# Four reorderings around the seam of two attention phases: context keys split ahead of the layer norm, output seeds between the turns, both softmaxes in another order

## The chip, the cores and the metric

The kernel runs on the 8 cores of one Trainium2 chip. Each core computes half of the queries of one of four sequences, with no exchange between cores, so the metric is the time of the slowest core in device microseconds (us). Each core has TensorE (PE, matmuls, with its weight loads PEld), ScalarE (ACT), VectorE (DVE), GpSimd (POOL) and SyncE (SP, here only the DMA queue). Each engine runs its own list of instructions in order; semaphores join them.

## The reference

One decoder layer on x (4 x 512 x 512), float32:

```python
x = layernorm(x + attn(x))          # latent attention, 16 heads of 128
x = layernorm(x + xattn(x, ctx))    # cross attention, 16 heads of 32, 64 context keys (48 + 16, two softmaxes)
x = layernorm(x + ffn(x))           # 8 experts, 6 routed, 2 shared

# attn:  q = rms(x Wqa) Wqb;  c, k_pe = split(x Wkva);  k, v = rms(c) Wkvb;  rope on q_pe, k_pe
#        out = softmax(q k^T / sqrt(128)) v Wo
# xattn: q = LN(x Wq + bq) per head; k = LN(ctx Wk + bk) per head; v = ctx Wv + bv
#        out = (softmax(q k_main^T) v_main + softmax(q k_dca^T) v_dca) Wo + bo
```

## The kernel before, in words

Every float32 matrix is split in a rounded high part (`_hi`, float32r) and the rest (`_lo`), and a product is three float32r matmuls (hi hi, lo hi, hi lo). The high part is a copy on ScalarE, the rest is a subtraction on VectorE or GpSimd that reads the source and the high part.

The program has three blocks of instructions, one after the other: `attention_phase`, `cross_phase`, `ffn_phase`. At the end of a block all engines meet before any of them starts the next one.

**Attention.** The own 256 queries are two tiles of 128 (t = 0, 1), and the 16 heads are 16 periods (n = 0 to 15), written out by hand for each engine; heads come in pairs j that share weights. In period n TensorE turns the probabilities of head n and computes the scores of head n + 1 tile by tile, then the output product of head n - 2 (`output`, L493), the values of head n - 1 (`values`, L483), and weighs the latents with the probabilities of head n (`weigh`, L472). VectorE takes row maxima (L937), inverts the sums and scales the exponentials to probabilities (L942, L949), and takes the low parts pT_lo (L954), o_lo (L964) and ol_lo (L959). ScalarE does the exponentials (`softmax(n + 1, t)`, L713, an ACTIVATE with a read of its accumulator behind it), the high parts pT_hi (L720), o_hi (L734), ol_hi (L728), and the high parts of the weights: `split_vo(j, part)` (L702) rounds one half (128 x 640) of the value and output weights of a pair. The first half is rounded in an odd period, the second in the even period behind it, in ScalarE's `period(n)` between `keep_values(n - 1)` and `softmax(n + 1, 1)`. GpSimd waits for both halves and takes the low part of all 1280 columns (L1120); behind it in its queue stand the low part of the next query and key weights (L1115), the rotation of the queries (L238 to L250), and in some periods a quarter of the cross query weights (L1156). On VectorE `less_means` (L1016, L1018) stands at the end of periods 4, 6, 8, 10 and 12: it takes each head's mean out of the context keys (period 4) or of a quarter of the cross query weights (periods 6 to 12). L1018 reads and writes SBUF only. The low part of pT of the next period stands behind it.

At the end of the block the context keys are turned (L528), rounded by ScalarE (kT, xkT_hi, L807), and VectorE takes their low part xkT_lo (L1075), as the last instruction of its block, behind the layer norm (L1059 to L1072). GpSimd spreads both parts over the heads (L1176, kb_hi then kb_lo), as the last instructions of its block. TensorE fills with eight matmuls (L591) and turns the two normed tiles (L603).

**Cross attention.** TensorE fills (L1324), projects the queries, and turns them (L1292). For four groups d of four heads it opens the scores with the bias (`open_scores`, L1302), adds the scores (`scores`, L1265), turns the probabilities (`turn_probs`, L1334), multiplies them with the values (`attend`, L1265) and with the output weights (`output`). `open_output(t)` (L1318, L1319) seeds the output bank of tile t with the residual and the bias: two float32 passes and one short product. It stands among the scores. VectorE subtracts the maxima (`shift`), sums and inverts (`invert`), and takes the low parts (`split_probs` L1505, `split_heads` L1510). GpSimd scales the probabilities (L1241). ScalarE does exponentials (L1412), high parts of turned probabilities (`keep_probs` L1416) and of the heads (`keep_heads` L1421).

Of the kernel before, what the change touches and what calls it, by code (L numbers as in the profile page):

```python
# [9 lines left out]
ALU = mybir.AluOpType  # L10
# [74 lines left out]
def f32(ap):  # L85
    return ap.bitcast(F32)
# [31 lines left out]
def attention_phase(nc, kept, dram):  # L118
# [7 lines left out]
    with ExitStack() as ctx:  # L126
# [480 lines left out]
        def _(act):  # L607
# [103 lines left out]
            def softmax(n, t):  # L711
                act.wait_ge(s["max_done"], QT * n + t + 1)
                act.activation(S[t][:, :], S[t][:, :], ACT.Exp, bias=neg_max[:, n % 2, t:t + 1], scale=1.0,  # L713
                               accum_out=total[:, n % 2, t:t + 1]).then_inc(s["exp_done"], 1)
# [15 lines left out]
            def keep_values(n):  # L730
                act.wait_ge(s["o_done"], n + 1)
                if n:
                    act.wait_ge(s["y_done"], QT * n)
                act.activation(o_hi[:, :], value, ACT.Copy).then_inc(s["o_hi_kept"], 1)  # L734
# [15 lines left out]
            def period(n):  # L750
                j = n // 2 + 2
                keep_turned(n, 0)
                if n == H - 1:
                    keep_xwq(DT - 1)
                keep_turned(n, 1)
                if n == H - 1:
                    act.wait_ge(s["k_scaled"], 1)
                    act.activation(k_var[:, 1, :], k_var[:, 0, :], ACT.Sqrt, bias=eps_a[:, 2:3], scale=1.0 / HD)\
                       .then_inc(s["kv_parts"], 1)
                if n % 2 == 0 and j - 1 < PAIRS:  # L760
                    split_q(j - 1)
                if n + 1 < H:
                    softmax(n + 1, 0)
                if n == 1:
                    keep_q(2)
                if n in KV_PERIODS:

                    i = KV_PERIODS.index(n)
                    act.wait_ge(s["kv_done"], i + 1)
                    act.activation((k_sel, v_sel)[i][:, :], QK[:, :], ACT.Copy).then_inc(s["kv_kept"], 1)  # L770
                keep_values(n - 1)
                if n % 2 == 0 and 0 < j - 2:
                    split_vo(j - 2, 1)
                if n + 1 < H:
                    softmax(n + 1, 1)
                if n % 2 == 0 and j < PAIRS:
                    keep_q(j)
                if n > 1 and n % 2 == 1 and j < PAIRS:
                    keep_k(j)
                keep_latent(n)  # L780
                if n == 1:
                    keep_k(2)
                if n % 2 == 1 and j + 2 < PAIRS:
                    split_qk(j + 2)
                if n % 2 == 1 and j - 1 < PAIRS:
                    split_vo(j - 1, 0)
                if n == KV_PERIOD + 4:
                    act.wait_ge(s["centred"], 4)
                    act.activation(k_sq[:, :], k_sel[:, :], ACT.Square).then_inc(s["k_squared"], 1)
                c, odd = divmod(n - XWQ_PERIOD - 2, 2)  # L790
                if 0 <= c < DT - 1 and not odd:
                    keep_xwq(c)
# [73 lines left out]
        def _(dve):  # L866
# [95 lines left out]
            def split_values(n):  # L962
                dve.wait_ge(s["o_hi_kept"], n + 1)
                dve.tensor_tensor(o_lo[:, :], value, f32(o_hi[:, :]), ALU.subtract).then_inc(s["o_lo_kept"], 1)  # L964
# [89 lines left out]
            for n in range(H):  # L1054
                period(n)
            split_values(H - 1)
            for t in range(QT):
                dve.wait_ge(s["y_done"], QT * (H - 1) + t + 1)
                dve.bn_stats(bn[:, t, :], Y[t][:, :]).then_inc(s["moments"], 1)  # L1059
                if t:  # L1060

                    dve.wait_ge(s["sd_done"], 1)
                    dve.reciprocal(rs[:, 0:1], sd[:, 0:1]).then_inc(s["moments"], 1)
                dve.wait_ge(s["moments"], 2 * t + 1)
                dve.bn_aggr(mv[:, t, :], bn[:, t, :]).then_inc(s["moments"], 1)
# [5 lines left out]
            dve.wait_ge(s["moments"], 2 * QT + 3)  # L1071
            dve.tensor_scalar(x1[:, 1, :], Y[1][:, :], mv[:, 1, 0:1], rs[:, 1:2], ALU.subtract, ALU.mult)\  # L1072
               .then_inc(kept["x1_last"], 1)
            dve.wait_ge(s["kv_parts"], 3)
            dve.tensor_tensor(kT_lo[:, :, :], kT[:, :, :], f32(kT_hi[:, :, :]), ALU.subtract).then_inc(s["k_scaled"], 1)  # L1075

        @block.gpsimd
        def _(pool):
# [102 lines left out]
def cross_phase(nc, kept, experts, dram):  # L1181
# [8 lines left out]
    with ExitStack() as ctx:  # L1190
# [70 lines left out]
        def _(pe):  # L1261
# [53 lines left out]
            def open_output(t):  # L1315

                pe.wait_ge(kept[("x1_first", "x1_last")[t]], 1)
                pe.matmul(Y[t][:, :], ident[:, :], x1[:, t, :], start=True, stop=False)  # L1318
                pe.matmul(Y[t][:, :], sel[:, ROWS - 1, :], rows[:, :], start=False, stop=False)  # L1319
# [41 lines left out]
            turn_q(0)  # L1361
            open_scores(0)
            open_scores(1)
            open_output(0)
            turn_q(1)
            for t in range(QT):
                scores(0, t)
                scores(1, t)
            open_output(1)
            for d in range(2, DT):  # L1370
                open_scores(d)
                for t in range(QT):
                    scores(d, t)
            turn_probs(0)
            turn_probs(1)
            attend(0)
            attend(1)
            output(0)
            turn_probs(2)
# [10 lines left out]
        @block.scalar  # L1390
        def _(act):
            def square(t):

                act.wait_ge(s["q_done"], t + 1)
                act.activation(sq[:, t, :], Q[t][:, :], ACT.Square).then_inc(s["squared"], 1)

            def root(t):

                act.wait_ge(s["var_done"], t + 1)
                act.activation(dev[:, t, :], var[:, t, :], ACT.Sqrt, bias=eps[:, 0:1], scale=1.0)\  # L1400
                   .then_inc(s["rooted"], 1)

            def keep_q(t):

                act.wait_ge(s["turned_q"], t + 1)
                act.activation(qT_hi[:, :, t * P:(t + 1) * P], QT_OUT[t][:, :].rearrange("p (d q) -> p d q", q=P),
                               ACT.Copy, scale=ln_wb[:, 0, 0:1]).then_inc(s["qT_hi"], 1)

            def exponential(d):

                act.wait_ge(s["sub_done"], 2 * d + 2)
                act.activation(ex[:, d, :, :, :], ex[:, d, :, :, :], ACT.Exp).then_inc(s["exp_done"], 1)  # L1412

            def keep_probs(d):
                act.wait_ge(s["turned_p"], d + 1)
                act.activation(pT_hi[:, d, :, :], PT[d % 2][:, :].rearrange("p (j q) -> p j q", j=2), ACT.Copy)\  # L1416
                   .then_inc(s["pT_hi"], 1)

            def keep_heads(d):
                act.wait_ge(s["ctx_done"], d + 1)  # L1420
                act.activation(cT_hi[:, d, :], C[d % 2][:, 0:NQ], ACT.Copy).then_inc(s["cT_hi"], 1)  # L1421

            round_turned(act, kept, 1)
            act.wait_ge(s["set"], 2)
            square(0)
            root(0)
            square(1)
            keep_q(0)
            root(1)

            act.activation(warm[:, 0:1], eps[:, 0:1], ACT.Exp)
            keep_q(1)
            experts["split_gu_hi"](act, 0, 0)
            exponential(0)
            experts["split_gu_hi"](act, 0, 1)
            exponential(1)
            keep_probs(0)
            exponential(2)
            keep_probs(1)
            keep_heads(0)  # L1440
            exponential(3)
            keep_heads(1)
            keep_probs(2)

            experts["split_gu_hi"](act, 1, 0)
            keep_probs(3)
            keep_heads(2)
            keep_heads(3)
            experts["split_gu_hi"](act, 1, 1)

            act.activation(warm[:, 1:2], eps[:, 0:1], ACT.Sqrt)
            for t in range(QT):
                act.wait_ge(s["moments"], 3 * t + 2)
                act.activation(sd[:, t:t + 1], mv[:, t, 1:2], ACT.Sqrt, bias=eps[:, 1:2], scale=1.0)\
                   .then_inc(s["sd_done"], 1)
            act.wait_ge(s["moments"], 2 * QT + 2)
            act.activation(x2[:, 0, :], Y[0][:, :], ACT.Identity, bias=neg[:, 0:1], scale=rs[:, 0:1])\
               .then_inc(kept["x2_first"], 1)

        @block.vector  # L1460
        def _(dve):
# [41 lines left out]
            def split_probs(d):  # L1503
                dve.wait_ge(s["pT_hi"], d + 1)
                dve.tensor_tensor(pT_lo[:, d, :, :], PT[d % 2][:, :].rearrange("p (j q) -> p j q", j=2),  # L1505
                                  f32(pT_hi[:, d, :, :]), ALU.subtract).then_inc(s["pT_lo"], 1)
# [22 lines left out]
            invert(1)  # L1529
            split_probs(0)  # L1530
            shift(3)
            split_probs(1)
            split_heads(0)
            invert(2)
            split_heads(1)
            invert(3)
            split_probs(2)
            split_probs(3)
            split_heads(2)
# [621 lines left out]
```

## Time and profile before

| | |
|---|---|
| median of 3 runs | 278.05 us (277.89 to 278.18) |
| the profiled execution | 276.79 us |
| its span, slowest core (core 5) | 275.0 us |
| spans of the eight cores | 272.8 to 275.0 us |
| busy share of the span | PE 90%, PEld 76%, DVE 71%, ACT 59%, POOL 55% |

The span goes from a core's first to its last instruction; what lies around it in the profiled execution is 276.79 - 275.0 = 1.79 us. Times below are counted from the start of the span.

### The profile page before, as it was taken

Reading aid. Unit: us, or ns where it says so; the run is one execution under the profiler, and the core shown is the slowest. Engines: PE = TensorE matmul, PEld = TensorE weight load, DVE = VectorE, ACT = ScalarE, POOL = GpSimd, SP = SyncE. Lnnn points to the kernel's source line nnn. Section 1 sums busy time; section 2 is a strip of 40 time slices with the busy share of each in tenths; the row PEclk is TensorE's granted clock in tenths of the full one; section 3 lists DMA queues with packets and bytes.
Section 4 is the critical chain, followed back from the end, with each engine's and each line's share of the span. In section 5 each row is a group of like instructions: output and inputs, shape, how many; then the busy total and the mean of one; then the engine's idle time right before and its main releaser. Section 6 shows DMA issues by size and latency. Waiting matters only on the chain. (4 is left out here: it accounts for less than half of the span.)

```text
span 275.0 us, 4313 instructions; the slowest of 8 cores (272.8 to 275.0 us)
## 1 busy us (share of the span) xinstructions
PE 248.1 (90%) x1475; PEld 208.1 (76%) x1475; DVE 196.4 (71%) x389; ACT 161.3 (59%) x317; POOL 152.0 (55%) x123
## 2 busy tenths in 40 slices
PE   7997768999999999999998869878899999999992
PEld 7996646688587877787877647657779999999991
DVE  2368677749568898989997454498575999785734
ACT  3288677857559677677867431642765745542442
POOL 3046569557183856957597147046242699863420
PEclk9999799999999999999999997997999999999999
DMA  5999331504028020303000408500029457452002
GB/s 122 277 307 286 133 97 50 161 6 161 0 65 249 23 95 12 106 5 113 0 1 0 155 15 259 192 4 0 0 44 284 161 165 231 140 155 76 4 1 76
DMA packets 15634, 29.10 MB, mean 106 GB/s; under 512 B 2582, under 2 KB 5206, under 8 KB 15612
## 3 DMA queue, kind: packets, MB, share of 16 engines
q1 hardware_dynamic: 15532, 28.69, 34.0%
q8 instruction: 12, 0.20, 0.3%
q0 software_dynamic: 80, 0.13, 0.2%
q14 instruction: 10, 0.08, 0.1%
HBM read 26.85 MB, written 0.52 MB: 100 GB/s over the span
## 5 line engine op out<-in xcount | busy, mean ns | idle before, releaser
L1611 POOL TENSOR_TENSOR gu_lo<-gu_raw,gu_hi 128x512 fp32r<-128x512 f32 (+1 forms) x24 | 31.3, 1328 | 5.9 <-ACT gu_hi L1600 5.9
L1120 POOL TENSOR_TENSOR wvo_lo<-wvo_raw,wvo_hi 128x1280 fp32r<-128x1280 f32 x8 | 23.5, 2937 | 13.0 <-ACT wvo_hi L702 13.0
L713 ACT ACTIVATE X<-X,neg_max 128x512 f32<-128x512 f32 x32 | 21.1, 659 | 15.4 <-DVE neg_max L937 14.6
L1733 PE MATMUL GU<-xT_hi,gu_hi 128*128 128x256 f32 x112 | 28.2, 284 | 0.0
L1733 PE MATMUL GU<-xT_hi,gu_lo 128*128 128x256 f32 x112 | 28.0, 282 | 0.0
L954 DVE TENSOR_TENSOR pT_lo<-TR,pT_hi 128x512 fp32r<-128x512 f32 x32 | 21.8, 682 | 5.0 <-ACT pT_hi L720 4.7
L949 DVE TENSOR_SCALAR probs<-X,inv 128x512 f32<-128x512 f32 x32 | 24.0, 751 | 1.1
L937 DVE TENSOR_REDUCE neg_max<-X 128x1 f32<-128x512 f32 x32 | 21.7, 679 | 2.3 <-PE X L441 2.3
L458 PE MATMUL TR<-ident,probs 128*128 128x128 f32 x128 | 19.5, 275 | 3.8 <-DVE probs L949 2.1
L1733 PEld LDWEIGHTS GU<-xT_hi,gu_hi 128*128 128x128 f32 x112 | 21.4, 191 | 0.7 <-ACT xT_hi L93 0.4
L1733 PEld LDWEIGHTS GU<-xT_hi,gu_lo 128*128 128x128 f32 x112 | 21.4, 191 | 0.3
L472 PE MATMUL M<-pT_hi,c_hi 128*128 128x256 f32 x64 | 19.2, 300 | 2.1 <-DVE pT_lo L954 2.1
L2001 POOL TENSOR_TENSOR fh_lo<-h,fh_hi 128x256 fp32r<-128x256 f32 x12 | 9.8, 818 | 20.4 <-DVE fh_hi L1885 20.4
L458 PEld LDWEIGHTS TR<-ident,probs 128*128 128x128 f32 x128 | 15.0, 140 | 7.5 <-DVE probs L949 3.3
L720 ACT ACTIVATE pT_hi<-TR 128x512 fp32r<-128x512 f32 x32 | 18.4, 597 | 3.7 <-PE TR L458 3.5
L1828 ACT ACTIVATE silu<-GU,bias 128x256 f32<-128x256 f32 x16 | 7.5, 474 | 21.5 <-PE GU L1733 21.5
L1115 POOL TENSOR_TENSOR wqk_lo<-wqk_raw,wqk_hi 128x640 fp32r<-128x640 f32 x8 | 12.5, 1562 | 13.6 <-ACT wqk_hi L709 13.6
L250 POOL TENSOR_TENSOR q_lo<-q_rot,q_hi 128x512 fp32r<-128x512 f32 x7 | 8.9, 1277 | 17.4 <-ACT q_hi L679 17.4
L441 PE MATMUL X<-k_hi,q_hi 128*128 128x512 f32 x32 | 15.7, 491 | 2.7 <-DVE q_lo L897 1.7
L472 PE MATMUL M<-pT_lo,c_hi 128*128 128x256 f32 x64 | 18.0, 282 | 0.0
L472 PE MATMUL M<-pT_hi,c_lo 128*128 128x256 f32 x64 | 18.0, 282 | 0.0
L1733 PE MATMUL GU<-xT_lo,gu_hi 128*128 128x256 f32 x112 | 18.0, 283 | 0.0
(388 smaller groups left out, 790.2 us busy)
## 6 DMA issues: line engine op xcount, KB each, us to landing
gu_raw<-in_wgu_dram SPq DMA_DIRECT2D x6, 1024.0 KB, 7.1
wvo_raw<-in_wvo_dram SPq DMA_DIRECT2D x8, 640.0 KB, 4.5
dn_raw<-in_wdn_dram SPq DMA_DIRECT2D x6, 512.0 KB, 6.4
wqk_raw<-in_wqk_dram SPq DMA_DIRECT2D x8, 320.0 KB, 7.4
stage<-in_xwkv_dram SPq DMA_DIRECT2D x1, 1024.0 KB, 10.8
stage<-in_xwq_dram SPq DMA_DIRECT2D x1, 1024.0 KB, 7.5
stage<-in_xwo_dram SPq DMA_DIRECT2D x1, 1024.0 KB, 5.0
gu_raw<-in_wsu_dram SPq DMA_DIRECT2D x2, 512.0 KB, 4.6
```

The costliest lines, as they stand in the source:

```text
L441: mm = pe.matmul(S[t][:, :], lhsT, rhs, start=i == 0, stop=i == 2)
L458: mm = pe.transpose(TR[t][:, k * P:(k + 1) * P], probs[:, t, k * P:(k + 1) * P], ident[:, :])
L472: mm = pe.matmul(latent, lhsT, rhs, start=k == 0 and i == 0, stop=k == TT - 1 and i == 2)
L713: act.activation(S[t][:, :], S[t][:, :], ACT.Exp, bias=neg_max[:, n % 2, t:t + 1], scale=1.0, accum_out=total[:, n % 2, t:t + 1]).then_inc ...
L720: act.activation(pT_hi[:, :, t * P:(t + 1) * P], TR[t][:, :].rearrange("p (k q) -> p k q", k=TT), ACT.Copy).then_inc(s["pT_hi_kept"], 1)
L937: dve.tensor_reduce(neg_max[:, n % 2, t:t + 1], S[t][:, :], AX.X, ALU.max, negate=True)\
L949: dve.tensor_scalar(probs[:, t, :], S[t][:, :], inv[:, n % 2, t:t + 1], None, ALU.mult)\
L954: dve.tensor_tensor(pT_lo[:, :, t * P:(t + 1) * P], TR[t][:, :].rearrange("p (k q) -> p k q", k=TT), f32(pT_hi[:, :, t * P:(t + 1) * P]), ...
L1115: pool.tensor_tensor(wqk_lo[:, j % 2, :], wqk_raw[:, j % 2, :], f32(wqk_hi[:, j % 2, :]), ALU.subtract)\
L1120: pool.tensor_tensor(wvo_lo[:, j % 2, :], wvo_raw[:, j % 2, :], f32(wvo_hi[:, j % 2, :]), ALU.subtract)\
L1611: op = pool.tensor_tensor(gu_lo[:, k % 2, d, 0:width(k)], gu_raw[:, k % 2, d, 0:width(k)], f32(gu_hi[:, k % 2, d, 0:width(k)]), ALU.subtract)
L1733: mm = pe.matmul(GU[k % 2 * HT + a][:, u * NQ:(u + 1) * NQ], lhsT, rhs, start=i == 0, stop=i == len(steps) - 1)
```

## The change

Four edits, each only moves instructions within one engine's list; no instruction is added or taken away.

- ScalarE, attention: in even periods `softmax(n + 1, 1)` goes ahead of `split_vo(j - 2, 1)`.
- VectorE, attention: the low part of the context keys (`kT_lo`) goes from behind the layer norm to ahead of it.
- TensorE, cross attention: `open_output(0)` and `open_output(1)` go from among the scores to behind `turn_probs(0)` and `turn_probs(1)`, and `attend(0)` goes ahead of `turn_probs(1)`.
- ScalarE and VectorE, cross attention: `exponential(3)` goes ahead of `keep_heads(0)`; `invert(2)` goes ahead of `split_probs(1)` and `invert(3)` ahead of `split_heads(1)`.

```diff
@@ attention, ScalarE, period(n)
                 keep_values(n - 1)
+                if n + 1 < H:
+                    softmax(n + 1, 1)
                 if n % 2 == 0 and 0 < j - 2:
                     split_vo(j - 2, 1)
-                if n + 1 < H:
-                    softmax(n + 1, 1)
                 if n % 2 == 0 and j < PAIRS:
                     keep_q(j)
@@ attention, VectorE
             split_values(H - 1)
+            dve.wait_ge(s["kv_parts"], 3)
+            dve.tensor_tensor(kT_lo[:, :, :], kT[:, :, :], f32(kT_hi[:, :, :]), ALU.subtract).then_inc(s["k_scaled"], 1)
             for t in range(QT):
                 dve.wait_ge(s["y_done"], QT * (H - 1) + t + 1)
                 dve.bn_stats(bn[:, t, :], Y[t][:, :]).then_inc(s["moments"], 1)
...
                .then_inc(kept["x1_last"], 1)
-            dve.wait_ge(s["kv_parts"], 3)
-            dve.tensor_tensor(kT_lo[:, :, :], kT[:, :, :], f32(kT_hi[:, :, :]), ALU.subtract).then_inc(s["k_scaled"], 1)
@@ cross attention, TensorE
             open_scores(0)
             open_scores(1)
-            open_output(0)
             turn_q(1)
             for t in range(QT):
                 scores(0, t)
                 scores(1, t)
-            open_output(1)
             for d in range(2, DT):
                 open_scores(d)
                 for t in range(QT):
                     scores(d, t)
             turn_probs(0)
+            open_output(0)
+            attend(0)
             turn_probs(1)
-            attend(0)
+            open_output(1)
             attend(1)
             output(0)
@@ cross attention, ScalarE
             keep_probs(1)
+            exponential(3)
             keep_heads(0)
-            exponential(3)
             keep_heads(1)
@@ cross attention, VectorE
             shift(3)
+            invert(2)
             split_probs(1)
             split_heads(0)
-            invert(2)
+            invert(3)
             split_heads(1)
-            invert(3)
             split_probs(2)
```

## Rows read from the trace of the kernel before

**Rows 1.** Span and mean granted TensorE clock of a core.

```profile
core 4: 274.3 us, clock 0.981
```

**Rows 2.** Chain that ended last, core 5, pieces in order: start, us, what.

```profile
203.11 1.16 PE GU L1773 x4
```

**Rows 3.** Timeline, core 5, first seam: start, us, instruction, idle before.

```profile
156.76 0.42 ACT L807 ACTIVATE xkT_hi<-kT 128x256 fp32r<-128x256 f32 x1
157.26 1.89 POOL L1176 TENSOR_TENSOR kb_hi<-xkT_hi,head_mask 128x1024 fp32r<-128x1024 f32 x1 [5.60 <-ACT xkT_hi L807]
157.54 0.70 DVE L1059 BATCH_NORM_STATS2 bn<-Y 128x6 f32<-128x512 f32 x1 [1.05 <-PE Y L493]
160.55 0.41 DVE L1075 TENSOR_TENSOR xkT_lo<-kT,xkT_hi 128x256 fp32r<-128x256 f32 x1
161.04 1.89 POOL L1176 TENSOR_TENSOR kb_lo<-xkT_lo,head_mask 128x1024 fp32r<-128x1024 f32 x1 [1.89 <-DVE xkT_lo L1075]
160.31 1.09 PE L603 MATMUL X<-ident,x 128*128 128x128 f32 x8 [0.29 <-ACT x L862]
163.38 1.17 PE L1324 MATMUL xQ<-xwq_hi 128*128 128x512 f32 x4 [1.99 <-PEq L126]
```

**Rows 4.** Timeline, core 5, TensorE before the second seam.

```profile
201.69 1.09 PE L1272 MATMUL X<-ident,x 128*128 128x128 f32 x8 [0.27 <-ACT x L1457]
```

**Rows 5.** Windows, core 5: window; PE, PEld, DVE, ACT, POOL busy; clock; DMA.

```profile
164.00:168.00 4.00, 4.00 (x11) 2.62 (x10) 2.51 (x6) 0.46 (x1) 2.01 (x1) 0.57 0.84 260
188.00:192.00 4.00, 3.77 (x13) 3.19 (x14) 3.17 (x10) 0.84 (x2) 2.48 (x4) 0.57 0.00 0
```

**Rows 6.** Timeline, core 3, TensorE: start of cross phase, first output seed.

```profile
163.66 1.17 PE L1324 MATMUL xQ<-xwq_hi 128*128 128x512 f32 x4 [1.99 <-PEq L126]
173.23 1.02 PE L1318 MATMUL Y<-x,ident 128*128 128x512 f32 x2
```

**Rows 7.** Timeline, core 5, TensorE: seed, first two turns, attend(3).

```profile
174.53 1.02 PE L1318 MATMUL Y<-x,ident 128*128 128x512 f32 x2
183.78 0.66 PE L1334 MATMUL xQ<-ident,ex 128*128 128x128 f32 x4 [0.39 <-POOL ex L1241]
186.16 0.66 PE L1334 MATMUL xQ<-ident,ex 128*128 128x128 f32 x4 [1.72 <-POOL ex L1241]
195.84 0.39 PE L1265 MATMUL xV<-xpT_hi,vb_hi 128*128 128x256 f32 x1 [0.70 <-DVE xpT_lo L1505]
```

**Rows 8.** Timeline, core 4, TensorE: first turn of probabilities and attend(3).

```profile
184.06 0.66 PE L1334 MATMUL xQ<-ident,ex 128*128 128x128 f32 x4 [0.39 <-POOL ex L1241]
195.18 0.38 PE L1265 MATMUL xV<-xpT_hi,vb_hi 128*128 128x256 f32 x1 [0.67 <-DVE xpT_lo L1505]
```

**Rows 9.** Timeline, core 5, period 12: VectorE, then ScalarE.

```profile
133.66 0.68 DVE L937 TENSOR_REDUCE neg_max<-X 128x1 f32<-128x512 f32 x1
134.13 0.74 ACT L702 ACTIVATE wvo_hi<-wvo_raw 128x640 fp32r<-128x640 f32 x1
134.76 0.66 ACT L713 ACTIVATE X<-X,neg_max 128x512 f32<-128x512 f32 x1
```

**Rows 10.** Timeline, core 5: GpSimd and VectorE in periods 8, then 12.

```profile
109.57 1.58 POOL L1115 TENSOR_TENSOR wqk_lo<-wqk_raw,wqk_hi 128x640 fp32r<-128x640 f32 x1
110.07 1.63 DVE L1018 SCALAR_TENSOR_TENSOR stage<-mean,stage 128x512 f32<-128x512 f32 x1
134.94 2.93 POOL L1120 TENSOR_TENSOR wvo_lo<-wvo_raw,wvo_hi 128x1280 fp32r<-128x1280 f32 x1 [0.97 <-ACT wvo_hi L702]
137.53 0.90 DVE L1018 SCALAR_TENSOR_TENSOR stage<-mean,stage 128x512 f32<-128x512 f32 x1
```

**Rows 11.** Timeline, core 5, feed-forward: VectorE and GpSimd close together.

```profile
208.71 1.22 DVE L1631 TENSOR_TENSOR dn_lo<-dn_raw,dn_hi 128x1024 fp32r<-128x1024 f32 x1
208.87 1.65 POOL L2001 TENSOR_TENSOR fh_lo<-h,fh_hi 128x256 fp32r<-128x256 f32 x1 [6.62 <-DVE fh_hi L1885]
```

**Rows 12.** Page, groups: instruction, count | busy us, mean ns | idle before, releaser.

```profile
L2001 POOL TENSOR_TENSOR fh_lo<-h,fh_hi 128x256 fp32r<-128x256 f32 x12 | 9.8, 818 | 20.4 <-DVE fh_hi L1885 20.4
```

## The prediction

> **What bounds the kernel now.** I read the spans and clocks of the cores first, then the chain of waits, then the timelines of the stages that the change touches. All cores are alike: 272.8 to 275.0 us, clock about 0.98 (core 4: 0.981 [rows 1]). The chain that ended last is TensorE's matmuls without a break of weight from 203.11 us on [rows 2], the feed-forward block, which the change does not touch. So I ask only how much earlier that block starts. Ahead of it lie three places where TensorE is held up.
>
> First, the seam between attention and cross attention. TensorE's last turns end at 160.31 + 1.09 = 161.40, and its next instruction starts at 163.38. What ends last before it is GpSimd's kb_lo, 161.04 to 162.93, and that had waited for VectorE's xkT_lo at 160.55 [rows 3]. At the second seam TensorE itself is last: turns end at 202.78 [rows 4], the next block starts at 203.11 [rows 2], 0.33 us later, against 1.98.
>
> Second, the clock. Right behind the first seam, and again at 188 to 192, the granted clock has a mean of 0.57 over four microseconds [rows 5]: it is at 1.2 instead of 2.4 GHz for most of them. Both falls come after holes in TensorE's work: 1.99 us at the seam, 1.72 us ahead of the second turn [rows 3, 7].
>
> Third, in attention VectorE, ScalarE and GpSimd hand heads around nearly without slack.
>
> **The seam (kT_lo ahead of the layer norm): -1.6.** xkT_hi ends at 157.18. VectorE is idle there until bn_stats at 157.54, having waited 1.05 us for TensorE [rows 3], so the 0.41 us of xkT_lo fit into its wait but for some 0.1. GpSimd then takes kb_lo directly behind kb_hi: 157.26 + 2 x 1.89 = 161.04, or up to 161.4 if VectorE's subtraction holds it up. Then TensorE's turns are last: 161.40 + 0.33 = 161.73 instead of 163.38, -1.65; with the 0.1 on VectorE I take -1.6.
>
> **The first fall of the clock: -1.5.** The hole shrinks from 1.99 us to 0.33, which is what the second seam has, and there no core shows a fall. The price is to be read from core 3, whose clock did not fall here: from the first fill to the first seed it takes 173.23 - 163.66 = 9.57 us [rows 6]; core 5 takes 174.53 - 163.38 = 11.15 [rows 3, 7]. So 1.58 us come back at most; nothing if the clock falls anyway. Seven cores of eight have this fall.
>
> **Cross attention (seeds, and the order of the second softmax): -1.05 on core 5, -0.1 on core 4.** A seed is 174.53 to 175.90 on TensorE, 1.37 us (two passes of 1.02 and the short product). Where it stood, TensorE now waits for VectorE instead. Only the turn of the second query tile comes 0.28 us earlier, since the seed delayed it; all behind it follows, down to the first turn of probabilities (183.78 to 183.5).
>
> From that turn on I lay out the new order with time 0 there. Seed 0 fills 0.4 to 1.8; attend(0) waits for pT_lo until 2.1 and ends at 2.9 (before, turn 1 came at 186.16 - 183.78 = 2.4, so it is 0.5 late); turn 1 to 3.3; seed 1 to 4.6. attend(1) waits for pT_lo of group 1: turn, 0.6 on ScalarE, 0.7 on VectorE, behind invert(2), which adds nearly 0.1; 5.0 to 5.8. output(0) takes six matmuls of 0.23, to 7.2, turn 2 to 7.5. output(1) needs split_heads(1), which now stands behind invert(3) and its scaling, about 7.8; it ends at 9.2. Turn 3, attend(2), and attend(3) 2.0 behind turn 3, as before: 11.2. Before it was 195.84 - 183.78 = 12.06 on core 5 with the fall, and 195.18 - 184.06 = 11.12 on core 4 without it [rows 7, 8]. So at full clock the new order is no shorter (+0.1): what it hides of the seeds it pays with the later turn 1 and split_heads(1). Its gain is that the 1.72 us hole is gone, and with it the second fall, 0.94 us. With the 0.28: -1.05 on core 5, -0.1 to -0.2 on core 4. Bounds: -1.4 if the two VectorE moves cost nothing, -0.2 if a fall comes back elsewhere.
>
> **Attention (exponential ahead of the weight rounding): +1.6.** This is where I expect a loss, though the edit looks like a gain. In period 12 the second row max ends at 134.34, o_hi at about 134.2; the rounding takes 134.13 to 134.87 and the exponential 134.76 to 135.42 [rows 9]. Swapped, the exponential starts at 134.38, 0.4 us earlier, but VectorE is busy with its own list until 135.45 and started its reciprocal at 135.56: it gains 0.1. In period 14 alone it gains 0.7 on the probabilities; there the values product then waits for wvo_lo, and I count -0.1. The rounding, on the other hand, ends 0.9 later where the exponential must wait for the row max (periods 6 to 12), and 0.67 later where it need not (2, 4, 14). GpSimd waits for it (0.97 us of idle before wvo_lo [rows 10]), so GpSimd's whole queue moves by that.
>
> That would be harmless, were it not for L1018. It lasts between 0.90 and 1.63 us, and in each of its five cases with 128 rows its end stands 0.55 or 0.56 us behind the end of the GpSimd instruction that ran when it began: 109.57 + 1.58 = 111.15 and 110.07 + 1.63 = 111.70; 134.94 + 2.93 = 137.87 and 137.53 + 0.90 = 138.43 [rows 10]. So it waits for GpSimd, then takes 0.55. With GpSimd later, I get its new end period by period from the same two timelines. Period 4: the 1.57 us instruction it waits for ends 0.67 later, +0.67. Period 6: +0.92. Period 12: wvo_lo ends at 138.8, +0.91. Period 8 is the other way: at 110.07 GpSimd is now still in wvo_lo, which ends at 110.5, so L1018 gets in ahead of wqk_lo and ends at 111.05, -0.65, of which TensorE can use some -0.6. Period 10: wvo_lo ends at 124.8 instead of an instruction at 125.14, -0.3, of which -0.2 counts. pT_lo of the next head stands behind L1018, TensorE waits for it with at most 0.4 us to spare, and the loss goes through. Sum: 0.67 + 0.92 - 0.6 - 0.2 + 0.91 - 0.1 = +1.6. Bounds: -0.4 (GpSimd's shift costs nothing and the exponentials gain), +2.4 (the two negative terms fail).
>
> **Sum.** Core 5: -1.6 - 1.5 - 1.05 + 1.6 = -2.55, to 272.4. Core 4, with one fall only: -1.6 - 1.5 - 0.15 + 1.6 = -1.65, from 274.3 [rows 1] to 272.65. The slowest core goes from 275.0 to about 272.7: -2.3, and the profiled execution from 276.79 to 274.5. That execution lies 1.26 below the median of the runs shown, 278.05, so I carry the difference over: 278.05 - 2.3 = 275.75.
>
> **Rivals.**
> - *GpSimd gets in ahead of kT_lo (slower).* VectorE's subtraction and GpSimd's kb_hi now wait for the same event, xkT_hi. In the feed-forward block a VectorE subtraction from SBUF that began 0.16 us ahead of a GpSimd one made that last 1.65 us, twice the mean of its group, 0.82 [rows 11, 12]. If here GpSimd comes first, kT_lo waits until 159.15, the layer norm starts 1.9 us late, the seam is at 163.6 (+0.25), and the hole keeps the clock's fall (0 instead of -1.5). Core 4: +0.25 + 0 - 0.15 + 1.6 = +1.7, to 276.0; core 5 +0.8, to 275.8: slowest +1.0, 279.0. It decides from the point where GpSimd starts first. For it: both wait for one semaphore. Against: GpSimd starts 0.08 us behind the event (157.18 to 157.26 [rows 3]), and VectorE, which stands idle at its wait too, starts sooner behind ScalarE elsewhere in the same timelines.
> - *The delays of GpSimd do not reach VectorE.* The attention term is then -0.2 instead of +1.6: slowest core -4.1, 274.0. Against it stand the five equal distances.
> - *The clock falls elsewhere.* Among the scores TensorE now has holes of about 1.0, 0.8, 1.2 and 0.6 us in nine, where the seeds stood. A fall there or at the seam gives back 0.3 to 1.5: 276.8.
>
> The Trainium skill ("Advanced Engine Details and Errata", VectorE Performance Modes, Mode Summary) says that VectorE's second SBUF port is shared with GpSimd, so that two-port VectorE instructions and GpSimd instructions block each other. By this rule the first rival is a race for the port, at 279.0; rows 10 and 11 agree that either can be the one that waits, but no row shows who wins a start 0.05 us apart.
>
> **How the numbers follow.** Forecast 275.75: 0.55. Delays without effect, 274.0: 0.15. Clock falls elsewhere, 276.8: 0.14. GpSimd first, 279.0: 0.16. A measurement here can tell some 0.2% (0.56 us) from no change. Faster: the first two and most of the third, 0.79; within 0.2%: 0.05; slower: 0.16. The range goes from 273.6 (second case, 0.4 lower) to 277.4 (third case at its dear end) and leaves out the fourth.
>
> **What would show it.** Right: in the changed kernel kb_lo directly behind kb_hi, the hole at the seam near 0.35 us, clock 1.0 behind it and at 188 to 192; wvo_lo 0.7 to 0.9 later against the exponential; L1018 longer in periods 4, 6 and 12 and shorter in 8; the last attention turns some 1.6 us later than 161.4. Wrong: kT_lo longer than 1 us with bn_stats behind 158 (rival one); the attention block no later than before (rival two); a clock of 0.5 between the two query turns and the first turn of probabilities (rival three).

## The result and the profile after

| | before | after |
|---|---|---|
| median | 278.06 us (7 runs) | 275.78 us (7 runs) |
| ratio | | 0.9916, 95% interval 0.9898 to 0.9935 |
| profiled execution | 276.79 us | 274.94 us |
| span of the slowest core | 275.0 us (core 5) | 273.2 us (core 2) |

The kernel is 2.3 us faster, where 2.3 was forecast (275.75). In some executions the cores of one die or of both run some per cent longer at a lower granted clock: the ratios here and below leave such executions out, the medians are over all of them.

Spans and mean granted clocks of the eight cores of the changed kernel:

```profile
core 0: 272.2 us, clock 0.990
core 1: 271.3 us, clock 0.990
core 2: 273.2 us, clock 0.982
core 3: 272.7 us, clock 0.979
core 4: 271.9 us, clock 0.990
core 5: 272.4 us, clock 0.990
core 6: 270.5 us, clock 0.998
core 7: 272.1 us, clock 0.989
```

Core 5 is at 272.4, as forecast; core 2 is the slowest. To compare kernels stage by stage, each core's span is cut at four instructions of TensorE. In the changed kernel, core 5, they are (timeline: start, us, instruction, idle before):

```profile
33.88 0.63 PE L458 MATMUL TR<-ident,probs 128*128 128x128 f32 x4 [0.66 <-ACT q_raw L651]
163.35 1.16 PE L1324 MATMUL xQ<-xwq_hi 128*128 128x512 f32 x4 [0.32 <-PEq L126]
181.89 0.65 PE L1334 MATMUL xQ<-ident,ex 128*128 128x128 f32 x4 [0.46 <-POOL ex L1241]
200.52 1.17 PE L1773 MATMUL GU<-gu_hi 128*128 128x512 f32 x4 [0.32 <-PEq L1190]
```

The attention stage, from the first turn of probabilities to the first fill, takes 129.47 us; the scores stage, to the first turn of the cross probabilities, 18.54; the outputs stage, to the feed-forward block, 18.63. The feed-forward block takes 71.9 to 72.1 us on every core, before and after. Before, the first turn on core 5 was at 33.95 and the three stages took 129.43, 20.40 and 19.33 [rows 2, 3, 7]. So the attention stage kept its length, and 1.86 and 0.70 us went from the two others.

The seam on core 5 of the changed kernel, timeline:

```profile
158.37 0.42 ACT L807 ACTIVATE xkT_hi<-kT 128x256 fp32r<-128x256 f32 x1
158.82 0.43 DVE L1058 TENSOR_TENSOR xkT_lo<-kT,xkT_hi 128x256 fp32r<-128x256 f32 x1 [0.73 <-ACT xkT_hi L807]
158.86 2.13 POOL L1176 TENSOR_TENSOR kb_hi<-xkT_hi,head_mask 128x1024 fp32r<-128x1024 f32 x1 [4.99 <-ACT xkT_hi L807]
159.16 0.70 DVE L1061 BATCH_NORM_STATS2 bn<-Y 128x6 f32<-128x512 f32 x1
160.96 1.89 POOL L1176 TENSOR_TENSOR kb_lo<-xkT_lo,head_mask 128x1024 fp32r<-128x1024 f32 x1
161.93 1.10 PE L603 MATMUL X<-ident,x 128*128 128x128 f32 x8 [0.27 <-ACT x L862]
```

VectorE got in 0.04 us ahead of GpSimd, on each of the eight cores. kb_hi takes 2.13 instead of 1.89 us, kb_lo stands directly behind it, and the hole in TensorE is 0.32 us instead of 1.99 [rows 3]. The last turns begin at 161.93; before it was 160.31 [rows 3].

Core 5 in the two windows that had a clock of 0.57 [rows 5] (window; busy time of PE, PEld, DVE, ACT, POOL; granted clock; DMA):

```profile
164.00:168.00 4.00, 4.00 (x17) 2.61 (x15) 2.47 (x6) 0.45 (x2) 2.06 (x1) 1.00 0.47 92
188.00:192.00 4.00, 3.84 (x22) 3.03 (x22) 2.35 (x5) 1.86 (x4) 1.53 (x3) 1.00 0.00 0
```

Both falls are gone, on all eight cores. But on cores 1, 2, 4 and 7 there is a new one, among the scores. Core 2, the same columns, and its timeline of TensorE:

```profile
177.00:181.00 4.00, 2.84 (x11) 2.41 (x10) 3.47 (x11) 2.10 (x3) 0.41 (x1) 0.65 0.01 2
```

```profile
173.95 0.66 PE L1292 MATMUL xV<-ident,xqn 128*128 128x128 f32 x4 [0.93 <-DVE xqn L1471]
176.17 0.39 PE L1265 MATMUL X<-kb_hi,xqT_hi 128*128 128x256 f32 x1 [0.59 <-DVE xqT_lo L1477]
178.30 0.80 PE L1302 MATMUL X<-kb_hi,xqb_hi 128*128 128x512 f32 x1 [1.16 <-DVE ex L1491]
...
182.69 0.60 PE L1334 MATMUL xQ<-ident,ex 128*128 128x128 f32 x4
```

The three holes 0.93, 0.59 and 1.16 stand on every core; where the seeds had stood, TensorE now waits for VectorE. From 178.30 to 182.69 core 2 takes 4.39 us, core 5 without a fall 3.53. That 0.86 makes core 2 the slowest: it has this fall and one at 28 us, and cores 1, 4 and 7 have only this one of the two.

VectorE and GpSimd around L1018 in periods 4, 6, 8, 10 and 12, core 5 of the changed kernel, timeline:

```profile
79.94 1.58 POOL L1115 TENSOR_TENSOR wqk_lo<-wqk_raw,wqk_hi 128x640 fp32r<-128x640 f32 x1
80.31 1.77 DVE L1018 SCALAR_TENSOR_TENSOR k_sel<-mean,k_sel 128x512 f32<-128x512 f32 x1
82.00 0.68 DVE L954 TENSOR_TENSOR pT_lo<-TR,pT_hi 128x512 fp32r<-128x512 f32 x1
...
96.08 1.58 POOL L1115 TENSOR_TENSOR wqk_lo<-wqk_raw,wqk_hi 128x640 fp32r<-128x640 f32 x1
96.25 1.96 DVE L1018 SCALAR_TENSOR_TENSOR stage<-mean,stage 128x512 f32<-128x512 f32 x1
...
109.09 2.96 POOL L1120 TENSOR_TENSOR wvo_lo<-wvo_raw,wvo_hi 128x1280 fp32r<-128x1280 f32 x1 [1.96 <-ACT wvo_hi L702]
111.57 1.03 DVE L1018 SCALAR_TENSOR_TENSOR stage<-mean,stage 128x512 f32<-128x512 f32 x1
112.01 2.02 POOL L1115 TENSOR_TENSOR wqk_lo<-wqk_raw,wqk_hi 128x640 fp32r<-128x640 f32 x1
112.52 0.68 DVE L954 TENSOR_TENSOR pT_lo<-TR,pT_hi 128x512 fp32r<-128x512 f32 x1
...
122.78 2.95 POOL L1120 TENSOR_TENSOR wvo_lo<-wvo_raw,wvo_hi 128x1280 fp32r<-128x1280 f32 x1 [1.88 <-ACT wvo_hi L702]
125.57 0.70 DVE L1018 SCALAR_TENSOR_TENSOR stage<-mean,stage 128x512 f32<-128x512 f32 x1
...
136.46 2.95 POOL L1120 TENSOR_TENSOR wvo_lo<-wvo_raw,wvo_hi 128x1280 fp32r<-128x1280 f32 x1 [1.89 <-ACT wvo_hi L702]
138.00 1.96 DVE L1018 SCALAR_TENSOR_TENSOR stage<-mean,stage 128x512 f32<-128x512 f32 x1
139.88 0.68 DVE L954 TENSOR_TENSOR pT_lo<-TR,pT_hi 128x512 fp32r<-128x512 f32 x1
```

Each L1018 still ends 0.54 to 0.56 us behind the GpSimd instruction that ran when it began (79.94 + 1.58 = 81.52 and 80.31 + 1.77 = 82.08; 136.46 + 2.95 = 139.41 and 138.00 + 1.96 = 139.96). In period 8 it is now that of wvo_lo, and GpSimd's next one is the longer for it, 2.02 instead of 1.58 us [rows 10]. In period 12 GpSimd now waits 1.89 us for ScalarE's rounding, where it waited 0.97 [rows 10].

### The profile page after: what moved, and what is told of

It is laid out like the page before. It is cut to its first block and busy times, and to the rows that moved or that the text cites. A ratio compares the mean times of both kernels' runs of the same rounds, so it can differ in the third digit from the quotient of the medians.

```text
span 273.2 us, 4313 instructions; the slowest of 8 cores (270.5 to 273.2 us)
## 1 busy us (share of the span) xinstructions
PE 247.4 (91%) x1475; PEld 207.1 (76%) x1475; DVE 198.4 (73%) x389; ACT 161.4 (59%) x317; POOL 152.9 (56%) x123
```

## The experiments

The theory is the sum of the prediction: the seam and the first clock fall give, the attention's softmax order takes 1.6 us through L1018, the cross edit gives what its clock fall cost. The rivals: the softmax order costs nothing, the seam's gain hangs on who gets in first, the clock falls elsewhere. All runs below are paired with runs of the kernel before on the same chip. The median of that kernel was 277.93 to 278.56 us there, so kernels of different runs are better compared by their ratios than by their times.

### The changed kernel without the softmax order

```diff
-                if n + 1 < H:
-                    softmax(n + 1, 1)
                 if n % 2 == 0 and 0 < j - 2:
                     split_vo(j - 2, 1)
+                if n + 1 < H:
+                    softmax(n + 1, 1)
```

> The changed kernel with the first edit undone: in attention ScalarE rounds the second half of the weights ahead of the second exponential again. Theory (GpSimd, held up by the late rounding, holds up L1018 of VectorE): attention ends 1.6 us earlier, where it ended before (last turns at 160.3 instead of 161.9 on core 5), L1018 lasts 0.9 to 1.6 us again; time 1.6 us below the changed kernel, about 274.2, 1.4% below the kernel before. Rival (the delays do not reach VectorE, the edit is worth -0.2 to 0): time as the changed kernel, 275.8 or a little above.

Measured: 274.42 us, ratio 0.9879 (0.9830 to 0.9928). L1018 is back at 1.07, 1.02, 1.62, 1.01 and 0.89 us. The attention stage takes 127.6 to 127.9 us on seven of the eight cores instead of 129.3, which is the 1.65 us expected; on the eighth the clock fell at 42 us. Part of it was given back: on six cores the clock fell among the scores for twice as long as in the changed kernel, and their scores stage took 20.26 us instead of 18.54 (no fall) or 19.47 (short fall). Why it lasts longer there is not shown. The interval overlaps that of the changed kernel (0.9898 to 0.9935), so it is the stage that shows the gain, not the time.

### The kernel before with the softmax order alone

The reverse of the diff above, applied to the kernel before.

> The kernel before with the first edit alone (exponential ahead of the rounding of the weights). Theory: attention ends 1.6 us later, time 278.06 + 1.6 = 279.7, slower by 0.6%; L1018 at 1.8, 1.9, 1.0, 0.7 and 1.9 us. Rival (the exponential is on the path and the edit helps): 277.9 or less. A third: the time moves by less than 1.6 because the seam or the clock absorbs some.

Measured: 279.35 us, ratio 1.0050 (1.0026 to 1.0074): slower by 1.4 us, where 1.6 was expected. L1018 takes 1.78, 1.95, 1.02, 0.72 and 1.96 us, and the attention stage 131.0 us on most cores instead of 129.3. With the first run this is the same 1.65 us from both sides: the edit by itself is a loss. On four cores the clock did not fall behind the seam (scores stage 18.8 instead of 20.4), which is what the third case of the expectation allows for.

### The kernel before with kT_lo ahead of the layer norm alone

```diff
             split_values(H - 1)
+            dve.wait_ge(s["kv_parts"], 3)
+            dve.tensor_tensor(kT_lo[:, :, :], kT[:, :, :], f32(kT_hi[:, :, :]), ALU.subtract).then_inc(s["k_scaled"], 1)
             for t in range(QT):
```

> The kernel before with the second edit alone (low part of the context keys ahead of the layer norm). Theory: the hole at the seam goes from 1.99 to about 0.33 us (-1.6), and the clock no longer falls behind it (-1.5); the fall at 188 to 192 moves 3 us earlier or stays on most cores; time 278.06 - 3.1 = 275.0. Rival (the clock's fall comes anyway, or moves into the cross phase at the same price): 276.4.

Measured: 275.32 us, ratio 0.9891 (0.9857 to 0.9926). The attention stage takes 127.7 to 127.9 us on six cores, the scores stage 18.82 to 18.84 on all eight, so the clock stays behind the seam everywhere. The second fall is still there, on six cores. This edit alone gives as much as the whole change.

### The kernel before with the cross attention's edits alone

The three hunks of the cross attention from the change, nothing else.

> The kernel before with the edits of the cross phase alone (seeds between the turns, both softmax orders). The hole at the seam and the clock's fall behind it stay. Theory: the query turn 0.28 us earlier, and the second fall, 0.94 us on those cores that have it, gone; but a fall among the scores, 0.86 us, on cores where the holes left by the seeds are wide enough; time between 277.0 (no fall among the scores) and 277.9 (such a fall on the slowest core). Rival (the new order itself saves time at full clock): under 276.8.

Measured: 278.48 us, ratio 0.9992 (0.9960 to 1.0024): no difference. A miss. The stages do what was expected: where the first fall is still there (six cores; core 0 has a fall among the scores instead, 19.46 us) the scores stage is 20.1 us instead of 20.40, and the outputs stage 18.6 on every core. But before, that stage took 19.3 us only on cores where the clock fell in it, and 18.38 on cores 4, 6 and 7 [rows 8]. For those it is now 0.25 longer, and 0.3 and 0.25 cancel. Core 4 was at 274.3 [rows 1], so the slowest core could gain 0.7 us at most; the interval does not tell that from nothing. The seeds and the order of the second softmax were run only together, so what each of them does alone is not shown.

### Means in PSUM, with the old and with the new softmax order

L1016 writes the means, and L1018 reads them, in an idle part of a PSUM bank. L1018 is left with one operand in SBUF. First on the changed kernel without the softmax order, then on the whole changed kernel.

```diff
-                    less_means(heads_of(k_sel[:, :]), mean[:, 0:XH], s["centred"], 2)
+                    less_means(heads_of(k_sel[:, :]), M[:, NQ:NQ + XH], s["centred"], 2)
...
-                    less_means(heads_of(stage[:, c, :]), mean[:, 0:XH], s["centred"], 4 + 2 * c)
+                    less_means(heads_of(stage[:, c, :]), M[:, NQ:NQ + XH], s["centred"], 4 + 2 * c)
```

> The changed kernel with the first edit undone (as e1), and the means of L1016 kept in a free part of a PSUM bank instead of SBUF, so that L1018 reads only one operand from SBUF, as pT_lo does, which lasts 0.67 to 0.69 us all 32 times whatever GpSimd does. Theory (L1018 waits because its operands both come from SBUF while GpSimd works): L1018 lasts 0.6 to 0.7 us in all five periods instead of 0.9 to 1.6, and attention ends 1 to 2 us earlier than in e1: 272.4 to 273.4. Rival (L1018 is held up by something else than the operands' place): durations and time as in e1, 274.4.

> The changed kernel, first edit in place, with the means in PSUM as in e5. Theory: the edit's price was paid through L1018 alone, so that e6 and e5 differ by less than 0.5 us. Rival (the late weight rounding costs in another way, through the low parts of the weights or GpSimd's later work): e6 is again 1.4 us over e5.

Measured: 272.81 us, ratio 0.9804 (0.9783 to 0.9824), with the old order; 272.05 us, 0.9783 (0.9767 to 0.9798), with the new one. The groups of L1018 on core 5 of the second kernel (shortest, median, longest of a group in ns, starts, shapes):

```profile
L1018 DVE SCALAR_TENSOR_TENSOR stage<-M,stage x4: 691/692/692, 95.4 to 135.5; 128x512 f32<-128x512 f32 x4
L1018 DVE SCALAR_TENSOR_TENSOR k_sel<-M,k_sel x1: 691/691/691, 80.5 to 80.5; 128x512 f32<-128x512 f32 x1
```

L1018 no longer waits for GpSimd at all, and the order of the softmax no longer costs anything: the attention stage is 125.4 us with the new order and 125.5 with the old one. In the changed kernel the five took 1.77 + 1.96 + 1.03 + 0.70 + 1.96 = 7.42 us; five times 0.69 is 3.45. The difference, 3.97, is within 0.1 what the stage lost (129.3 to 125.4). With the old order the five took 5.61 us, 2.16 more than 3.45, and the stage lost 2.2 (127.7 to 125.5). So the waits of L1018 went through to TensorE, and the cause of the softmax order's loss is shown: it goes by L1018, and what else the order does to the stage is 0.1 us at most. Whether the new order gains something of its own these two leave open, as their intervals overlap.

The Trainium skill ("SBUF — State Buffer", SBUF: two separate sides) says that VectorE and GpSimd share one pair of SBUF ports as an exclusive lock, held for a whole instruction by the one that starts first, and that a VectorE instruction with two SBUF inputs wants it too, against a GpSimd instruction that reads SBUF. The rows agree: L1018 with both inputs in SBUF ends 0.55 us behind GpSimd, and with one input in PSUM takes 0.69, though GpSimd was at work during all five.

### GpSimd first at the seam

On the changed kernel without the softmax order, ScalarE does one more instruction on 128 elements behind xkT_hi, and kT_lo alone waits for it. GpSimd is then the first.

```diff
                 act.activation(kT_hi[:, :, :], kT[:, :, :], ACT.Copy).then_inc(s["kv_parts"], 1)
+                act.activation(warm[:, 0:1], eps_a[:, 0:1], ACT.Copy).then_inc(s["kv_parts"], 1)
...
-            dve.wait_ge(s["kv_parts"], 3)
+            dve.wait_ge(s["kv_parts"], 4)
```

> e1 with one small ScalarE instruction behind xkT_hi, for which only VectorE's kT_lo waits, so that GpSimd's kb_hi surely starts first. Theory of the port: kT_lo lasts about 2 us (it waits for kb_hi's end), the layer norm starts 1.6 to 1.9 us late, the seam's hole comes back in front of the last turns, and the clock falls behind it: 274.4 + 1.7 + up to 1.5, 276.1 to 277.6. Rival (who comes first makes no difference): 274.4 to 274.8.

Measured: 275.89 us, ratio 0.9937 (0.9912 to 0.9962), 1.5 us above the kernel that it was made from (0.9830 to 0.9928; the intervals just overlap). The seam on its core 5, timeline:

```profile
157.55 1.89 POOL L1177 TENSOR_TENSOR kb_hi<-xkT_hi,head_mask 128x1024 fp32r<-128x1024 f32 x1 [5.62 <-ACT xkT_hi L807]
157.59 2.13 DVE L1059 TENSOR_TENSOR xkT_lo<-kT,xkT_hi 128x256 fp32r<-128x256 f32 x1 [0.81 <-ACT warm L808]
159.65 0.69 DVE L1062 BATCH_NORM_STATS2 bn<-Y 128x6 f32<-128x512 f32 x1
159.80 1.89 POOL L1177 TENSOR_TENSOR kb_lo<-xkT_lo,head_mask 128x1024 fp32r<-128x1024 f32 x1 [0.36 <-DVE xkT_lo L1059]
162.39 1.75 PE L603 MATMUL X<-ident,x 128*128 128x128 f32 x8 [2.09 <-ACT x L863]
164.47 1.90 PE L1325 MATMUL xQ<-xwq_hi 128*128 128x512 f32 x4 [0.33 <-PEq L126]
```

The picture is the mirror of the changed kernel's. GpSimd is 0.04 us ahead and takes its bare 1.89; VectorE takes 2.13 for what lasts 0.43 when it is first, the layer norm starts 1.8 us later behind the end of xkT_hi, and TensorE has a hole of 2.09 ahead of its turns. Behind that hole the clock is down on this core (eight turns in 1.75 us instead of 1.10) and on three others; on four it is not. The 1.5 us in the time are less than what the mirrored seam costs a core. Where the clock fell neither in attention nor at the seam (cores 4 and 7), attention and scores stage together take 148.0 us, and on core 2, where it fell at the seam alone, 149.45; the kernel that it was made from takes 146.2 (its core 2, without a fall up to there). That is 1.8 and 3.3 us. But no core has a fall among the scores here, and that kernel had one on six cores, at 1.7 us each. So the first rival's mechanism is real, at 1.8 us without the clock and 3.3 with it; in the change it did not come to pass, because VectorE starts 0.04 us sooner behind ScalarE.

### Seed 0 in the hole ahead of the third score bank

On the changed kernel without the softmax order, to see whether the longest of the three holes brings the clock down.

```diff
+            open_output(0)
             for d in range(2, DT):
...
             turn_probs(0)
-            open_output(0)
             attend(0)
```

> e1 with open_output(0) back among the scores, but in the hole of 1.16 us ahead of open_scores(2); open_output(1) stays behind turn_probs(1). Theory (holes among the scores make the clock fall there, which costs up to 0.9 us on the slowest core and more where it lasts 7 us): the seed fills one hole, turn_probs(1) comes at once behind turn_probs(0) or 0.5 us earlier than in e1, and fewer cores have a fall at 174 to 181; time 273.4 to 274.2. Rival (the hole among the query turns alone is enough for the fall, or the hole ahead of turn 1 comes back with its own fall): 274.4 or more.

Measured: 274.57 us, ratio 0.9865 (0.9846 to 0.9885), the same as without it. A miss. The clock still falls on six cores, now for 3.4 us instead of 6.8, on two of them in the outputs stage and on four before the seed: on core 0 the seed's two passes at 175.81 already take 1.91 us instead of 1.02. Ahead of that fall TensorE had only the two shorter holes, 0.94 and 0.60 us.

### All holes among the scores filled, with and without means in PSUM

Nine matmuls of 128x512 into an idle bank, in all three holes.

```diff
             open_scores(1)
+            fill(Y[1], 3)
             turn_q(1)
             for t in range(QT):
                 scores(0, t)
                 scores(1, t)
+                fill(Y[1], (2, 4)[t])
```

> The changed kernel with the k and v means of the attention read from PSUM (which gave 272.05 us) and, in addition, nine matmuls of 128x512 into the idle bank Y[1] in the three holes of TensorE among the scores: three ahead of the second turn of the queries, two ahead of the second tile's scores, four ahead of the third score bank's opening. At 0.23 us each they take 0.69, 0.46 and 0.92 us of holes of 0.95, 0.60 and 1.16 us on the changed kernel's core 5. Theory (the holes bring the clock down to 0.5 among the scores, at 0.86 us on the path from the opening of the third score bank to the first turn of the probabilities): no fall between 172 and 182 us on any core, that stretch 3.5 us on every core, and 271.2 us (270.9 to 271.6). Rival 'the fall costs nothing that the slowest core sees, because its path there goes by VectorE and GpSimd': falls gone and 271.9 to 272.2. Rival 'filling is not what the clock wants': falls stay, 272.0 to 273.0.

> The changed kernel with those nine matmuls alone; the means stay in SBUF. Its slowest core was one with a fall among the scores (273.2 us of span against 272.4 on core 5, which had none), with 0.86 us more between the opening of the third score bank and the first turn of the probabilities. Theory: that fall is gone on all cores and the time is 0.7 to 1.0 below the changed kernel's 275.78: 274.9 us (274.6 to 275.3). Rival 'the slowest core is slow by its start and by GpSimd's race, not by the clock': 275.5 to 276.0.

Measured: with the means in PSUM 271.23 us, ratio 0.9774 (0.9746 to 0.9803); without 275.82 us, 0.9924 (0.9893 to 0.9954). Core 5 at 173 to 179 us, with the means in PSUM, unfilled first, then filled (columns as above):

```profile
173.00:179.00 6.00, 4.84 (x22) 4.17 (x21) 5.09 (x16) 2.10 (x3) 2.11 (x3) 0.72 0.01 4
```

```profile
173.00:179.00 6.00, 5.32 (x33) 4.33 (x33) 5.54 (x17) 2.10 (x3) 1.81 (x3) 1.00 0.11 40
```

The fall is gone on all sixteen cores of the two profiles, and the scores stage is 18.53 to 18.56 us on each, where the unfilled kernel with the means in PSUM had 19.45 to 19.47. So the holes are the cause, and 0.92 us the price in the stage. The time tells less. With the means in PSUM all eight cores had had the fall, and the median is 0.8 lower, though the two intervals overlap. In the changed kernel only four had it, and there the median did not move: a miss. The slowest core of the filled kernel, core 1 with 273.6 us, had lost its time at 29 to 32 and 43 to 46 us, in two falls that none of these edits touch.

### The first hole of the attention filled as well

Six matmuls more, ahead of the attention's first scores.

```diff
             seed(1)
+            for _ in range(6):
+                pe.matmul(S[0][:, :], ident_r[:, :], cT_hi[:, :], start=True, stop=True)
             for t in range(QT):
                 scores(0, t)
```

> The changed kernel with the nine matmuls among the scores (alone 275.82 us) and six matmuls of 128x512 more, into the idle bank of the first scores, in the hole of 1.68 us ahead of the attention's first scores. In the trace of the changed kernel that hole is 1.68 us on every core; from it to the first turn of the probabilities it is 4.20 us on core 1 (28).01 to the turn at 32.01), where the clock stays, and 5.58 us on core 5, where it falls: 1.4 us. Theory (the time is that of the core that fell there, so a fall taken away later shows nothing while this one stays): no fall on any core between 27 and 46 us, cores of 270.5 to 271.3 us of span as those without a fall had in the run before (270.5 to 271.2), and 273.2 us (272.8 to 273.8). Rival 'the slowest core is slow for another reason': 275.0 to 276.0. Rival 'six matmuls don't keep the clock': falls stay, 275.5 to 276.5.

(The "(28).01" in it is 27.81, the first row below.)

> The same with the means read from PSUM (with the nine matmuls alone 271.23 us, its cores without a fall at the start 266.7 to 267.1 us of span, its slowest 269.3). Theory: all cores at 266.7 to 267.3 us of span, and 269.1 us (268.6 to 269.6). Rivals as for the other: 270.8 to 271.8.

Measured: 274.80 us, ratio 0.9877 (0.9852 to 0.9901), without the means in PSUM; 271.24 us, 0.9760 (0.9716 to 0.9804), with them. A miss for both. In the changed kernel (core 1, then core 5) the hole is the same on all cores, and what comes behind it is not:

```profile
27.81 0.50 PE L441 MATMUL X<-k_hi,q_hi 128*128 128x512 f32 x1 [1.68 <-DVE q_lo L897]
32.01 0.63 PE L458 MATMUL TR<-ident,probs 128*128 128x128 f32 x4 [0.66 <-ACT q_raw L651]
...
28.30 0.80 PE L441 MATMUL X<-k_hi,q_hi 128*128 128x512 f32 x1 [1.68 <-DVE q_lo L897]
```

On core 1 the stretch takes 4.20 us, on core 5 it takes 5.58 (to 33.88): one core runs at 2.4 GHz, the other at 1.2. In the filled kernel, core 1, the timeline and then the window of the next holes:

```profile
28.45 0.50 PE L441 MATMUL X<-k_hi,q_hi 128*128 128x512 f32 x1 [0.28 <-DVE q_lo L899]
32.66 0.63 PE L458 MATMUL TR<-ident,probs 128*128 128x128 f32 x4 [0.67 <-ACT q_raw L653]
37.38 0.39 PE L472 MATMUL M<-pT_hi,c_hi 128*128 128x256 f32 x1 [1.51 <-DVE pT_lo L956]
40.28 0.65 PE L458 MATMUL TR<-ident,probs 128*128 128x128 f32 x4 [1.21 <-DVE probs L951]
41.73 0.79 PE L441 MATMUL X<-k_hi,q_hi 128*128 128x512 f32 x1 [0.80 <-POOL q_lo L250]
```

```profile
41.00:46.00 5.00, 4.27 (x15) 3.50 (x15) 3.73 (x7) 2.66 (x6) 5.00 (x3) 0.66 0.25 69
```

The first fall is gone on all eight cores, in both kernels. But behind the next holes, 1.51, 1.21 and 0.80 us, the clock now falls on three cores of the one and six of the other, at 1.5 us each (attention stage 130.8 instead of 129.3). It is no exchange core by core: in the changed kernel the same holes stand on the four cores that did not fall at 28, and none of them fell at 42, while core 1 of the kernel with nine fills fell at both. That the six fills make the fall at 42 more frequent is likely from 0 of 8 and 1 of 8 cores without them against 3 and 6 of 8 with them, and with one profile of each kernel not shown. The cores with neither are at 270.8 to 271.5 us, as the theory had it, but the slowest core is not one of them. Without the means in PSUM the ratio is still the lowest of the changed kernel with fills, 0.9877 against 0.9924 with nine and 0.9916 with none, and the intervals only just overlap: the six fills probably gave about 1 us, less than expected. The fastest kernels of the study are the one with the means in PSUM and the nine fills, 271.23 us, and the one with the six fills more, 271.24: 2.3 to 2.4% faster than before and, by the ratios, 1.4 to 1.6% below the changed kernel. How much of that the fills bring, beyond the 272.05 of the means alone, is not settled.

## Why the prediction was right, point by point

- **The seam: forecast -1.6, measured -1.65.** From the last turns to the first fill it was 163.38 - 160.31 = 3.07 us and is 163.35 - 161.93 = 1.42. The 0.1 allowed on VectorE was not there: in the run without the softmax order the last turns stand where they stood before (80.59 us behind the mean of period 4, L1016, in both).
- **The first fall: forecast -1.5, measured -1.57** (scores stage 20.40 to 18.83 with the kT_lo edit alone).
- **The attention: forecast +1.6, measured +1.75 at the last turns.** Counted from L1016 of period 4 (79.72 before, 79.59 after), the pT_lo behind L1018 comes 0.70, 1.64, 1.03, 0.72 and 1.65 us later in periods 4, 6, 8, 10 and 12. The steps are +0.70, +0.94, -0.61, -0.31 and +0.93, against +0.67, +0.92, -0.6, -0.2 and +0.91. Period 14 was mis-sized: +0.1, not -0.1.
- **Cross attention: forecast -1.05 on core 5, measured -0.99.** The 0.28 of the query turn came (0.29: 18.83 to 18.54 in the scores stage). Behind the first turn I had laid out the second turn at 2.9, the third at 7.2, output(1) at 7.8, the fourth turn at 9.2 and attend(3) at 11.2; they came at 2.88, 7.10, 7.86, 9.35 and 11.36. Before, on core 4 at full clock, the fourth turn came at 9.05 and attend(3) at 11.12. So the term "no shorter at full clock, +0.1" was too small: 18.63 against 18.38 for the stage, +0.25.
- **The sum on core 5.** The four come to -2.46, and the span fell by 2.6; the rest is that period 4 came 0.13 us sooner (L1016 at 79.59 instead of 79.72), by no more than that start differs between cores of one kernel.
- **The slowest core: forecast 272.7, measured 273.2.** The step "the slowest core follows cores 5 and 4" failed. Rival three, the clock falling among the scores, came true on four cores of eight, beside the forecast and not instead of it, at 0.86 us: it was set against the forecast with a chance of 0.14, and should have been a term of the sum for the slowest core. And core 4 did not go by 1.65 but by 2.4, because in this execution it had no fall at 28 us: its first turn of probabilities stands at 32.58 instead of 34.36.
- **The median.** I carried over a distance of 1.26 us between the median and the profiled execution. After, it is 0.84. The profiled execution came out at 274.94 instead of 274.5, so +0.44 and -0.42 cancel, and the 0.03 us between 275.75 and 275.78 are luck; the sum was good to about half a microsecond.
- **Rival one, GpSimd first:** did not occur. Made to occur, it cost the stages 1.8 us, and 3.3 where the clock fell at the seam, which is the 3.35 that I had put on core 4; the time rose by only 1.5. **Rival two, GpSimd's delays do not reach VectorE:** refuted by the softmax order taken away and put in alone, and by the means in PSUM.

## What to carry to other kernels

Before moving work between engines, look for VectorE instructions whose length varies though their shape does not, and compare their ends with GpSimd's: here five such instructions turned a harmless-looking order on ScalarE into 1.65 us, and one operand in PSUM took 3.9 us off the stage, more than the whole change. A kernel whose time is that of its slowest core hides gains that only some cores have, so compare stages core by core before believing a median. Filling one row of holes for the clock's sake may bring the slowest core little while another is left: here the nine fills took away every fall among the scores and the median stayed at 275.8.

## What the hardware showed that I had not expected

- VectorE and GpSimd, released by one event of ScalarE, start 0.04 us apart, and the one that is first has its bare time (0.43 or 1.89 us) while the other waits for its end (2.13 for either). In all eight cores of the changed kernel VectorE was first.
- The clock does not follow from the list of instructions and its holes alone. With the same hole of 1.68 us ahead of the same instruction, the clock of four cores of the changed kernel (0, 2, 3 and 5) fell to 1.2 GHz between 27.9 and 29.4 us and that of the four others did not; on core 3 it stayed down until 39.6, on the other three for 3.4 us.
- A fall stood behind several short holes as well as behind one long one: behind 0.93, 0.59 and 1.16 us on four cores of the changed kernel, and behind 1.51, 1.21 and 0.80 us on three cores of the kernel with all fifteen fills, but behind nearly the same three on no core of the changed kernel.
